# A first stage in eight half passes with interleaved weight preparation, and another order of loads in the last stage

### What is the reference?

```python
w = weight[adapter_ids]                       # one of 8 matrices of 1024x1024 for each sequence
c = einsum('bsi,boi->bso', x, w)              # first stage
qkv = clip(einsum('bsd,ed->bse', c, w_qkv), -8, 8)
q, k = layer_norm(q), layer_norm(k)           # then attention in 32 heads with a causal bias
x = x + einsum('bsd,ed->bse', attention, w_out)
h = x @ base_weight.T + base_bias + lora_B[ids2] @ (lora_A[ids2] @ x)
x = x + h @ W.T + b + (routed low-rank product of h with A and B, ranks 8, 16, 32 or 64)
```

### What does the change do?

The first stage goes over the tiles eight times, once for each quarter of the output columns and each half of the inner dimension. The weights lie in two buffers of half the size each, and the parts for the next half pass are turned and split during the tiles of this one, two in each of the first two steps and one in each of the next twelve; in the last half pass these are the parts of the query weight. The two inner halves of c are added from a stored partial sum. One step uses one accumulator bank, with both sequences side by side (256 columns each), and the hi and lo columns of the weight are added in PSUM by separate matmuls. The expert numbers are packed eight to a word, and TensorE reads one word for four steps. In the last stage the loads of A and of the low-rank rows are issued before the load of the activation.

```diff
-                        for k in range(KC):
-                            last = nc.tensor.matmul(
-                                acc[s][:, :], x_st[:, u, k, s, :, :].rearrange("p a n -> p (a n)"),
-                                wc[:, bass.ds(e, 1), k, :, :].rearrange("p e a n -> p (e a n)"),
-                                start=(k == 0), stop=(k == KC - 1))
...
+        def over_steps(main, tail):
+            for i in range(STEPS):
+                main(i)
+                if i >= 2 and place(i - 2)[1]:
+                    tail(i - 2)
+        def place(i):
+            n, t = divmod(i, NT)
+            return n // 2, n % 2, t, t % 2
+        def wc_blocks(i):
+            n, t = divmod(i, NT)
+            if t >= NT - 2:
+                return ()
+            first = NT * (n + 1) + (2 * t if t < 2 else t + 2)
+            return (first, first + 1) if t < 2 else (first,)
...
+            def turn_block(g):
+                pe.wait_ge(wc_loaded[g % RAW_SLOTS], 16 * (g // RAW_SLOTS + 1))
+                if g >= 3:
+                    pe.wait_ge(wc_lo_ready, g - 2)
+                for k in range(HC):
+                    last = nc.tensor.transpose(wc_bank(g)[:, k * P:(k + 1) * P], wc_raw[:, g % RAW_SLOTS, k, :], ident[:, :])
+                last.then_inc(wc_turned, 1)
...
+            def expert_products(i, s, packed):
+                _, h, t, u = place(i)
+                e = packed // E ** ((2 * t + s) % PACK) % E
+                if s == 0 and i >= 2:
+                    pe.wait_ge(c_summed, 2 * i - 2)
+                for k in range(HC):
+                    for a in range(2):
+                        last = nc.tensor.matmul(acc[u][:, s * QO:(s + 1) * QO], x_st[:, i % 3, k, s, :, :].rearrange("p a n -> p (a n)"),
+                                                wc[h][:, bass.ds(e, 1), k, a, :].rearrange("p e n -> p (e n)"),
+                                                start=(k == 0 and a == 0), stop=(k == HC - 1 and a == 1))
+                if s:
+                    last.then_inc(cpair_done, 1)
+            def step(i):                                   # TensorE
+                nonlocal packed
+                if i + 2 < 2 * NT:
+                    turn_x(i + 2)
+                if 2 * i % PACK == 0:
+                    n = 2 * i % B // PACK
+                    packed = pe.value_load(ids_pack[0:1, n:n + 1], min_val=0, max_val=E ** PACK - 1)
+                if i % NT == 0:
+                    pe.wait_ge(wc_lo_ready, i + NT)
+                pe.wait_ge(xs_hi_ready, i + 1)
+                pe.wait_ge(xs_lo_ready, i + 1)
+                late = wc_blocks(i)
+                for s in range(2):
+                    expert_products(i, s, packed)
+                    if s < len(late):
+                        turn_block(late[s])
...
+            def low_half(i):                               # ScalarE
+                u = i % 2
+                act.wait_ge(cpair_done, i + 1)
+                if i >= 1:
+                    act.wait_ge(c_summed, 2 * i)
+                nc.scalar.activation(c_low[:, :], acc[u][S:P, :], ACT.Copy).then_inc(c_low_ready, 1)
+            def step(i):
+                if i + 2 < STEPS:
+                    x_hi(i + 2)
+                late = wc_blocks(i)
+                for g in late[:1]:
+                    block_hi(g)
+                low_half(i)
+                for g in late[1:]:
+                    block_hi(g)
...
+            def step(i):                                   # VectorE
+                if i + 2 < STEPS:
+                    x_lo(i + 2)
+                late = wc_blocks(i)
+                for g in late[:1]:
+                    block_lo(g)
+                for s in range(2):
+                    add_halves(i, s)
+                for g in late[1:]:
+                    block_lo(g)
...
             def main_last(t, i, u):
+                if not (isinstance(t, int) and t == NT - 1):
+                    load_lora_a(t + 1)
+                    load_lora_rows(t + 1, i + u, 1 - u)
                 if not (isinstance(t, int) and t >= NT - 2):
                     load_act(F, t + 2, i + 1, u)
-                if not (isinstance(t, int) and t == NT - 1):
-                    load_lora(t + 1, i + u, 1 - u)
```

More of the change, by code:

```diff
@@ L44, in adaln_attention_ffn @@
     OB = QO // P
+    HC = KC // 2
+    PASSES = 2 * QUARTERS
+    STEPS = PASSES * NT
+    PACK = 8
     RANK = lora_a.shape[1]
@@ L110, in adaln_attention_ffn @@
         cond = ExitStack()
[L111 to L118, removed]
+        wc = [sb(f"wc{h}", [P, E, HC, 2, QO], F32R, cond) for h in range(2)]
+        x_st = sb("x_st", [P, 3, HC, 2, 2, S], F32R, cond)
+        over_w = sb("over_w", [P, 2 * KC * (D + FW) + HEADS * S - 4 * E * HC * QO - 3 * HC * 2 * P], F32, cond)
+        x_in = sb("x_in", [P, 3, HC, P], F32, cond)
+        over_act = sb("over_act", [P, 5 * D - 3 * HC * P], F32, cond)
+        x_tr = sb("x_tr", [P, 3, HC, P], F32, cond)
+        c_part = sb("c_part", [P, NT, QO], F32, cond)
+        wc_raw = sb("wc_raw", [P, RAW_SLOTS, HC, P], F32, cond)
+        c_sum = sb("c_sum", [P, 2, QO], F32, cond)
         cT_sb = sb("cT_sb", [P, 2, OB, P], F32, cond)
+        c_low = sb("c_low", [S, 2 * QO], F32, cond)
         cond.close()
@@ L231, in start, with c_tiles, wc_bank, wc_place @@
                 eng.sem_inc(counter, 1)
[L233 to L265, removed]
+        def over_steps(main, tail):
[6 more added lines that the diff above has]
+            return n // 2, n % 2, t, t % 2
+        def c_tiles(i):
+            q, _, t, _ = place(i)
+            return PAIRS * q + t // 2
+        def wc_blocks(i):
[4 more added lines that the diff above has]
+            return (first, first + 1) if t < 2 else (first,)
+        def wc_bank(g):
+            return (xps[0], xps[1], wps[1])[g % 3]
+        def wc_place(g):
+            n, b = divmod(g, NT)
+            if n == PASSES:
+                o, h = divmod(b, 2)
+                return tuple(w[:, HC * h:HC * (h + 1), o * P:(o + 1) * P] for w in (w0_hi, w0_lo))
+            e, ob = divmod(b, OB)
+            return tuple(wc[n % 2][:, e, :, a, ob * P:(ob + 1) * P] for a in range(2))
         def over_phases(eng, before, main, prep, tail, mid):
@@ L333, in blocks @@
         def blocks(p, b):
-            return KC * p + b
-        def w_banks(p, b):
-            return xps[2:4] if p == Q and b % 2 else wps
+            return KC * (p - 1) + b
         def nothing(*_):
@@ L362, in _ @@
                     sp.dma_start(ln_cols[:, n, :], col.rearrange("(k p) -> p k", p=P)).then_inc(cols_in, 16)
[L364 to L375, removed]
@@ L388, in tiles @@
[L388 to L410, removed]
-                    load_w(K, 0)
-                over_tiles(sp, main, nothing)
@@ L414, in reload, with load_block @@
[L414 to L418, removed]
+            def load_block(g):
+                if g >= NT * (PASSES + 1):
+                    return
+                n, b = divmod(g, NT)
+                if g >= RAW_SLOTS:
+                    sp.wait_ge(wc_turned, g - RAW_SLOTS + 1)
+                rows = wq_rows[b // 2, b % 2, :, :] if n == PASSES else wc_rows[n // 2, n % 2, b // OB, b % OB, :, :]
+                sp.dma_start(wc_raw[:, g % RAW_SLOTS, :, :].rearrange("p k n -> p (k n)"), rows).then_inc(wc_loaded[g % RAW_SLOTS], 16)
@@ new lines, in load_xT, with store_c @@
+            def load_xT(i):
+                if i < 2 * NT + 3:
+                    for r in range(3):
+                        sp.wait_ge(xT_stored[r], 16 * ((i - 1 - r) // 3 if i - 3 < 2 * NT else 0))
+                sp.wait_ge(xs_lo_ready, i - 2)
+                _, h, t, _ = place(i)
+                sp.dma_start(x_tr[:, i % 3, :, :], xT_d[t, :, HC * h:HC * (h + 1), :]).then_inc(xT_loaded[i % 3], 16)
+            def store_c(i):
+                q, _, t, u = place(i)
+                sp.wait_ge(cT_ready[u], c_tiles(i) + 2)
+                sp.dma_start(cT_d[t, :, OB * q:OB * q + OB, :], cT_sb[:, u, :, :]).then_inc(cT_stored[u], 16)
@@ new lines, in step @@
+            def step(i):
+                if i + 3 < 2 * NT:
+                    load_x(i + 3)
+                if i + 2 < 2 * NT:
+                    store_xT(i + 2)
+                if 2 * NT <= i + 5 < STEPS:
+                    load_xT(i + 5)
+                for g in wc_blocks(i):
+                    load_block(g + RAW_SLOTS)
+                if i >= 3 and place(i - 3)[1]:
+                    store_c(i - 3)
+                if i == STEPS - NT:
+                    load_w(K, 0)
+                if i == STEPS - 8:
+                    for w in range(2):
+                        load_act(Q, w, 0, w)
@@ L581, in tail_last @@
                 sp.dma_start(out_rows[bass.ds(t, 1), :, :].rearrange("a p d -> p (a d)"), nat[:, u, :]).then_inc(out_stored[u], 16)
[L583 to L587, removed]
+            for g in range(RAW_SLOTS):
+                load_block(g)
+                if g % 2:
+                    load_x(g // 2)
```

(203 more changed lines are left out.)

168 lines of the change are left out of this document (42 added, 126 removed).

### What does the profiler show before the change?

One profiled execution on the slowest core, in us unless ns is written; L12 is line 12 of the kernel. 1 busy time (PEld: TensorE's weight loads), 2 busy tenths in 40 slices (PEclk: granted clock), 3 DMA queues, 4 the chain that ended last, 5 costly groups with the idle time before them and its releaser, 6 DMA issues.

```text
span 1747.2 us, 32849 instructions
## 1 busy us (share of the span) xinstructions
PE 1679.0 (96%) x11482; PEld 1425.9 (82%) x11483; DVE 806.1 (46%) x1449; ACT 665.8 (38%) x1212; POOL 365.7 (21%) x267
## 2 busy tenths in 40 slices
PE   6998989898999999999999999999999999999999
PEld 5876767677888888887888888788889999898988
DVE  5675665754333333333677777611112332333332
ACT  5675666654333333333555554512122211111110
POOL 0111101012121232123334334321212221111110
PEclk9999999999999999999999999999999999999999
DMA  8674655642232323234443443243436544323231
GB/s 303 242 284 176 209 194 193 234 169 92 96 116 99 107 99 119 97 108 118 138 131 108 126 150 110 99 167 123 166 127 146 133 104 111 106 94 111 88 119 53
DMA packets 154150, 243.04 MB, mean 139 GB/s; under 512 B 84060, under 2 KB 100444, under 8 KB 153572
## 3 DMA queue, kind: packets, MB, share of 16 engines
q1 hardware_dynamic: 144868, 233.75, 41.1%
q10 hardware_dynamic: 9216, 8.39, 1.4%
HBM read 178.90 MB, written 63.20 MB: 139 GB/s over the span
## 4 chain that ended last, share of the span: by engine, by line
PE 85%; DVE 4%; issue 4%; DMA 3%; ACT 3%; SPq 1%; ACTq 0%; DVEq 0%
PE acc L777 51%; PE acc L652 12%; PE wps L777 6%; DVE wc L1133 2%; PE xps L887 2%; PE xps L762 2%; DMA la_raw<-in_L_cond_lora_A_w 2%; PE xps L870 2%; PE xps L751 2%; PE xps L709 2%; PE wps L684 2%; PE xps L627 1%; DVE c_sum L1161 1%; DMA wc_raw<-in_L_cond_weight 1%; SPq L462 1%
## 5 line engine op out<-in xcount | busy, mean ns | idle before, releaser
L777 PE MATMUL acc<-w_hi,act_hi 128*128 128x512 f32 (+1 forms) x1280 | 498.8, 390 | 2.6 <-DVE w_lo L1176 1.8
L777 PE MATMUL acc<-w_lo,act_hi 128*128 128x512 f32 (+1 forms) x1280 | 488.3, 382 | 0.0
L777 PE MATMUL acc<-w_hi,act_lo 128*128 128x512 f32 (+1 forms) x1280 | 488.3, 381 | 0.0
L1394 POOL TENSOR_TENSOR act_lo<-act_raw,act_hi 128x1024 fp32r<-128x1024 f32 x92 | 232.0, 2522 | 798.2 <-ACT act_hi L986 798.2
L777 PEld LDWEIGHTS acc<-w_hi,act_hi 128*128 128x128 f32 x1280 | 240.8, 188 | 50.1 <-issue 3.2
L652 PE MATMUL acc<-wc,x_st 128*128 x1024 | 259.6, 407 | 21.6 <-DVE c_sum L1161 9.5
L777 PEld LDWEIGHTS acc<-w_hi,act_lo 128*128 128x128 f32 x1280 | 240.5, 188 | 45.9
L777 PEld LDWEIGHTS acc<-w_lo,act_hi 128*128 128x128 f32 x1280 | 241.1, 188 | 42.2
L652 PEld LDWEIGHTS acc<-wc,x_st 128*128 128x128 f32 x1024 | 193.1, 193 | 74.0 <-issue 35.0
L1227 DVE TENSOR_SCALAR nat<-acc 128x512 f32<-128x512 f32 x64 | 44.3, 692 | 245.8 <-PE acc L777 245.8
L986 ACT ACTIVATE act_hi<-act_raw 128x1024 fp32r<-128x1024 f32 x92 | 98.5, 1071 | 67.7 <-PE wps L848 67.0
(11 more groups left out here) (145 smaller groups left out, 2229.6 us busy)
## 6 DMA issues: line engine op xcount, KB each, us to landing
wc_raw<-in_L_cond_weight SPq DMA_DIRECT2D x64, 512.0 KB, 6.2
x_tr<-xT_d SPq DMA_DIRECT2D x48, 512.0 KB, 3.3
act_raw<-cT_d SPq DMA_DIRECT2D x48, 512.0 KB, 4.1
gl_st<-g_d SPq DMA_DIRECT2D x64, 136.5 KB, 2.8
x_in<-in_x SPq DMA_DIRECT2D x16, 512.0 KB, 3.8
xT_d<-x_tr SPq DMA_DIRECT2D x16, 512.0 KB, 3.6
cT_d<-cT_sb ACTq DMA_DIRECT2D x64, 128.0 KB, 2.6
w_raw<-in_L_attn_w_qkv SPq DMA_DIRECT2D x16, 512.0 KB
```

Source lines behind the costliest of these rows:

```text
L777: last = nc.tensor.matmul(dst, a[:, u, k, :], w[:, k, cols], start=(k == 0 and n == 0), stop=(close and k == KC - 1 and n == 2))
L1394: nc.gpsimd.tensor_tensor(act_lo[:, u, :, :], act_raw[:, u, :, :], act_hi[:, u, :, :].bitcast(F32), ALU.subtract).then_inc(act_lo_ready[u], 1)
```

### How fast was the old version?

| | us |
|---|---|
| time, median of 3 runs | 1749.66 (1747.01 to 1749.69) |
| the profiled execution's own time | 1748.95 |
| its span | 1747.2 |
| TensorE busy in the span | 1679.0 (96%) |
| VectorE busy | 806.1 (46%) |
| ScalarE busy | 665.8 (38%) |
| first transpose of a weight block, from the span's start | 8.85 |
| first product with an expert's weight | 37.89 |
| first product of the query projection | 415.59 |

### Did it help?

Change in run time: +0.24%.

The changed kernel takes 1753.62 us (median of 12 runs, 1749.38 to 1757.47), the kernel before 1749.25 us in the same series: ratio 1.0024, 95% interval 1.0013 to 1.0034. It is slower by a quarter of a per cent, where the forecast's sum was 62 us less. The profiled execution took 1753.57 us with a span of 1751.8 us.

The account below looks back on a forecast made before the run. TensorE was taken to bound the first stage. The query projection starting 55 us earlier and about 7 us from the last stage made 62 us less than 1749.66; predicted 1690 us, between 1662 and 1730.

Parts of the forecast that it names:

- its pauses could be filled: First stage: TensorE pauses to turn and split weights and for accumulator sums; the change fills these pauses, moving no work off TensorE.
- 2.48 us of work: First stage, TensorE per step: products 1.88 us, transposes of a weight part 0.40, of c about 0.10, of x 0.10.
- 0.15 us for semaphores and uneven steps: First stage: allowance for semaphores and the uneven steps at the ends of a pass; 128 steps then take 337 us.
- The query projection was to start near 360 us: End of the first stage: the query projection begins near 360 us instead of 415.59, 55 us less.
- The product was mis-sized: First stage: a product of 256 columns takes half the 0.235 us of 512 columns, 0.118 us.
- a later start: First stage: the 128 steps can start at about 23 us instead of 37.89, with only 16 half blocks turned ahead.
- The way to a slower kernel that was named: First stage: unhidden stationary loads make a product 0.16 us, a step 3.2, the kernel near 1765 us; slower had chance 0.07.
- The last stage was right: Last stage: gathered A rows, loaded ahead of the activations, arrive early; about 7 us of 8.6 us idle return.

### Why was the prediction wrong?

The forecast was 1690 us, 60 us below before; the kernel came out 4 us above it. That the first stage is bound by TensorE and that its pauses could be filled was right in kind: with SyncE's order mended, the changed kernel kept TensorE busy for 350.7 of 368.7 us. What failed is the step from TensorE's own work to the time: 2.48 us of work and 0.15 us for semaphores and uneven steps were to make 2.63 us for each of the 128 steps, one pass of a tile over half the inner dimension, with nothing for transfers that come late. A step took 3.15. The query projection was to start near 360 us and started at 429.92, 70 us late.

**The main cause, 34.7 of the 70 us, is the order in which SyncE issues transfers.** The forecast priced the engines that compute and gave the transfers nothing, though the change rewrote SyncE's program. In the changed kernel the load of the next half tile of x stands behind the store of a turned one, which must wait for ScalarE's and VectorE's copies. So x left, in one case read from the timeline, 2.8 us before TensorE was ready for it, and took 3.7 us to land (4.0 is the median of these loads): TensorE waited 18.6 us for x in the first two of the eight half passes. The store of c stands behind the reload of a turned half tile, which waits for VectorE (111.9 us of SyncE's time between 190 and 380 us); it lands 3.4 us after it leaves, and keeps ScalarE waiting for the place, 29.1 us in that stretch. ScalarE then copies c and splits x late, and TensorE waits for it, 8.3 and 4.7 us. With x loaded two steps further ahead and c stored from ScalarE, nothing else changed, the query projection began at 395.20 us and the kernel took 1721.96 us instead of 1753.62. Storing c from ScalarE alone brought 11 us, loading x ahead alone 13, both 31: the waits hide each other in part, for with x ahead alone 6.5 us of the time won came back as a wait for ScalarE's copy of c. An estimated 4.6 of the 34.7 us are the clock: behind three of the stops of the changed kernel its granted clock fell to 1.2 GHz, and with both edits it was 1.00 in the whole stage. It was not the queue: with x loaded ahead and the store of c left on SyncE, only put first in its step, the kernel took 1719.36 us. The Trainium skill says the same, in "DMA: Bandwidth & Descriptors", section "Issuing engines are not separate DMA queues": starting transfers from several engines saves only the sequencer's time. These two runs agree, 1721.96 against 1719.36 us. And it was not the transfer rate: the DMA engines went from 223 to 266 GB/s in the first 120 us of the stage when asked earlier.

**The product was mis-sized: 0.130 us for 256 columns, not 0.118.** Half of 0.235 us, the time of 512 columns, supposes that the time goes with the columns down to 256. Down to 364 it does: the products of the last stage, in the changed kernel, come 0.167 us apart, and 0.235 and 0.167 are both 0.46 ns a column. At 256 it no longer does:

```profile
1563.27 0.33 PE L803 MATMUL wps<-w_lo,act_hi 128*128 128x364 f32 x1
1563.44 0.33 PE L803 MATMUL wps<-w_hi,act_lo 128*128 128x364 f32 x1
1563.61 0.33 PE L803 MATMUL wps<-w_hi,act_hi 128*128 128x364 f32 x1
```

16 products in 128 steps at 0.0125 us more are 25.6 us. The register work ahead of each product is not the reason: with constant expert numbers eight products still took 1.04 us. What does hold the shorter product up, a fixed part or the load of its stationary matrix, no run shows. The Trainium skill, "TensorE: Matmul & The Clock Gate", section "Back-to-back issue gap", gives 262 cycles for 256 columns as the gap of a matmul by itself, at 2.4 GHz an estimated 0.109 us; this trace, at a granted clock of 1.00, does not agree, and its 0.130 us stands.

**The rest of the 70 us** is a later start (26.80 us where 23 was said, 3.8 us) and about 6 us by which semaphores, the reading of the expert numbers and uneven steps went over the allowance of 0.15 us a step. This is what the subtraction leaves, and the parts overlap. With both edits to SyncE's order a step took 2.88 us, 0.25 over the forecast, of which the products are 0.20. Packing the expert numbers eight to a word did not make them free, and the forecast had no term for them: with constant numbers, no word read and no register work, and SyncE's order as it was, the kernel was 21 us faster (1735.59 us).

**The way to a slower kernel that was named**, loads of the stationary matrix not hidden behind 256 columns and 0.16 us a product, did not happen at that size: a product cost 0.0125 us more than was said, not 0.042, and whether the loads cause that is open. That its step of 3.2 us and its 1765 us lie near the measured 3.15 and 1753.62 is a coincidence; the kernel came out slower by another way.

**The last stage was right, and a little better.** With the gathered A matrices loaded ahead of the activation, 7 us were to return of 8.6 us of listed idle time; the 15 distances between the last stage's 16 tiles shrank by 11.8 us. Idle time is counted from the modelled end of the product before, so it is shorter than the distance that a wait adds between starts: in one tile of the kernel before, a listed wait of 0.64 us made the next start come 0.96 us after the last instead of 0.17. This part alone made the old kernel faster by 0.9% [0.6, 1.2]. In the changed kernel the time behind the first stage gave back 9.7 of the 14.3 us that the first stage lost.

### What carries over to other kernels?

Where a change moves work into the pauses of one engine, walk through the program of the engine that issues the transfers, step by step: what does it wait for ahead of each transfer, when does the transfer leave, and is the lead longer than its landing time? Issue first what waits for nothing; a store that frees a buffer does not belong behind a wait for the next step's data. Price a shorter matmul between rows of a shorter and a longer one from the trace, not by halving one, and undo two small waits together before calling either cheap.

### What did the runs show of the hardware?

- A product with f32r operands and a new stationary matrix each time comes 0.235 us after the last at 512 columns and 0.130 us at 256, the latter with and without register work for its address; the last stage's products of 364 columns come 0.167 us apart.
- A word read into TensorE's registers every fourth step, the arithmetic for two numbers in each step and the address of each product cost about 21 us over 128 steps, 0.16 us a step. By the medians of the trace a read took 0.30 us, the register work behind it 0.15 us and the register work for one product 0.046 us.
- In the changed kernel the granted clock fell to 1.2 GHz behind waits of 2.24, 2.46 and 1.84 us, and not behind one of 2.53 us. Eight products of 256 columns then took up to 1.85 us instead of 1.04.
- The store of c, 128 KB, landed after much the same median time from ScalarE's queue (3.8 us) as from SyncE's (3.5 us) in the half passes from 146 to 380 us.
